# Attention with gated experts: a new order of the work on every engine, with K2 projected first and the banks dealt anew

## The diff under test

The same instructions, with the same shapes, are issued in another order on TensorE, VectorE, ScalarE and GpSimd, and the 14 uses are dealt anew to the three banks. K2 of the next batch is projected first in a step instead of fourth. Variance and rsqrt guess of K1 move from the start of a step to the end of the one before. On ScalarE, the float16 copies of Q, K1 and K0 go between the second and the third exponential of their group, and those of K2 ahead of its group. On GpSimd, `context_low` (y_lo) goes ahead of `low(n, "K1")`, the copy of the dca keys behind the affine part of K2, and `xb` ahead of the affine part of K0. On TensorE, three products (`mix`, `queries`, K1) are cut into two halves, of which the first runs ahead of the third score tile of its group. Lines that begin with "-" or "+" are removed or added; "..." marks what is left out.

```diff
-BANK_OF = {"V0": 0, "V1": 1, "cT": 2, "K2": 0, "V2": 1, "mt1": 1,
+BANK_OF = {"K2": 0, "V0": 1, "cT": 2, "V1": 0, "V2": 1, "mt1": 0,
            "Wo": 2, "xT": 0, "K0": 1, "mt2": 2, "Q": 0, "mt3": 2,
            "K1": 1, "mt0": 2}
...
 # VectorE
                     if st.c:
                         maxima(st.b, 1, 2, 4)
                     if st.a:
-                        head_var(n, "K1")
+                        add_bias(st, n, "K2")
                     if st.c:
                         shifts(st.b, 1)
                     if st.e:
                         row_stats(m, st.parity)
+                    if st.a:
+                        head_var(n, "K2")
                     if st.d:
                         low_rows(st, "cT", c_lo, c_hi, s["c_hi_ready"], st.b)
-                    if st.a:
-                        add_bias(st, n, "K2")
...
                         context(st.b, 0)
-                    if st.a:
-                        head_var(n, "K2")
...
                         maxima(n, 1, 0, 2)
+                    if st.e:
+                        head_var(m, "K1")
...
 # ScalarE
-                def exps(b, g):
+                def exps(b, g, tiles):
...
                     if st.c:
-                        exps(st.b, 0)
+                        exps(st.b, 0, (0, 1))
                     if st.a:
                         high(n, "Q")
+                    if st.c:
+                        exps(st.b, 0, (2,))
+                    if st.a:
+                        square(st, n, "K2")
                         values(st, "V0")
-                        guess(n, "K1")
-                        values(st, "V1")
                     if st.d:
                         high_rows(st, "cT", c_hi, s["c_hi_ready"])
                     if st.a:
+                        guess(n, "K2")
+                        values(st, "V1")
+                    if st.e:
+                        row_center(m, st.parity)
+                    if st.a:
                         values(st, "V2")
                     if st.e:
-                        row_center(m, st.parity)
                         context_high(m, st.parity)
                         row_guess(m)
                     if st.c:
                         shift_rows(st, "mt1", 1)
-                    if st.a:
-                        square(st, n, "K2")
-
-                    if st.c:
-                        exps(st.b, 1)
+
+                    if st.c:
+                        exps(st.b, 1, (0, 1))
                     if st.a:
                         high(n, "K1")
-                        guess(n, "K2")
+                    if st.c:
+                        exps(st.b, 1, (2,))
...
-                    if st.c:
-                        exps(st.b, 2)
                     if st.a:
                         high(n, "K2")
+                    if st.c:
+                        exps(st.b, 2, (0, 1, 2))
                     if st.e:
                         guess(m, "K0")
...
                         square(st, m, "K1")
+                        guess(m, "K1")
...
 # GpSimd
                     if st.a:
                         low(n, "Q")
-
+                        affine(n, "K1")
+                    if st.e:
+                        context_low(m, st.parity)
+                    if st.a:
+                        low(n, "K1")
+                        affine(n, "K2")
                         ng.tensor_copy(kT[npar][:, :, MAIN:W],
                                        kdT[:, :, one(n, DCA)]).then_inc(s["kd_copied"], 1)
-                        affine(n, "K1")
-
-                    if st.a:
-                        low(n, "K1")
-                    if st.e:
-                        context_low(m, st.parity)
-                    if st.a:
-                        affine(n, "K2")
-
-                    if st.a:
                         low(n, "K2")
...
 # TensorE
                         tops(st.b, st.parity, 1, 2, 4)
+                    if st.a:
+                        project(st, "K2")
                     if st.c:
                         scores(st, 0, (2,))
                     if st.a:
                         project(st, "V0")
-                        project(st, "V1")
                     if st.d:
                         pe.wait_ge(s["ctx_ready"], st.b * NG)
                         turn_rows(st, "cT", ctxn[:, :, :].rearrange("t h d -> t (h d)"))
                     if st.a:
-                        project(st, "K2")
+                        project(st, "V1")
                         project(st, "V2")
...
                         tops(st.b, st.parity, 2, 2, 4)
+                    if st.d:
+                        mix(st, 0)
+                    if st.c:
                         scores(st, 1, (2,))
                     if st.d:
-                        wait_free(pe, st, "Wo")
...
+                        mix(st, 1)
```

More of the change, by code:

```diff
@@ L873, in shift_rows @@
                                   ACT.Copy, scale=-1.0 / UNIT).then_inc(w_free[st.bank(use)], 1)
-                def exps(b, g):
+                def exps(b, g, tiles):
                     at_least(act, s["pv_ready"], b * NG + (g - 1))
-                    for k in range(3):
+                    for k in tiles:
                         n = b * (3 * NG) + (3 * g + k)
@@ L942, in body @@
                     if st.c:
-                        exps(st.b, 3)
+                        exps(st.b, 3, (0, 1))
                     if st.e:
                         high(m, "K0")
+                    if st.c:
+                        exps(st.b, 3, (2,))
+                    if st.e:
                         guess(m, "Q")
@@ L999, in body @@
                         low(n, "Q")
-                        ng.tensor_copy(kT[npar][:, :, MAIN:W],
-                                       kdT[:, :, one(n, DCA)]).then_inc(s["kd_copied"], 1)
                         affine(n, "K1")
-                    if st.a:
-                        low(n, "K1")
                     if st.e:
@@ L1009, in body @@
                     if st.a:
+                        low(n, "K1")
                         affine(n, "K2")
-                    if st.a:
+                        ng.tensor_copy(kT[npar][:, :, MAIN:W],
+                                       kdT[:, :, one(n, DCA)]).then_inc(s["kd_copied"], 1)
                         low(n, "K2")
-                    if st.e:
-                        affine(m, "K0")
-                    if st.a:
                         at_least(pool, s["x1_ready"], st.b)
@@ L1023, in body @@
                     if st.e:
+                        affine(m, "K0")
                         low(m, "K0")
@@ L1040, in _, with three @@
                 nt = nc.tensor
-                def three(dst, m, left, right, depth, cols):
+                def three(dst, m, left, right, depth, cols, half=None):
                     parts = [(k, i, j) for k in range(depth) for i, j in ((0, 0), (0, 1), (1, 0))]
+                    mid = len(parts) // 2
                     for n, (k, i, j) in enumerate(parts):
+                        if half is not None and (n >= mid) != (half == 1):
+                            continue
                         last = nt.matmul(dst, left[i][:, k, cols[0]:cols[0] + m], right[j][:, k, :],
@@ L1056, in turn_rows, with project, queries, mix @@
                     last.then_inc(w_ready[st.bank(use)], 1)
-                def project(st, tile):
+                def project(st, tile, half=None):
                     k = int(tile[1])
-                    wait_free(pe, st, tile)
-                    three(work[st.bank(tile)][0:ROWS[k], :], ROWS[k], (y_hi, y_lo), w["w" + tile[0].lower()], KK,
-                          (FIRST_KEY[k],)).then_inc(w_ready[st.bank(tile)], 1)
+                    if half != 1:
+                        wait_free(pe, st, tile)
+                    last = three(work[st.bank(tile)][0:ROWS[k], :], ROWS[k], (y_hi, y_lo), w["w" + tile[0].lower()],
+                                 KK, (FIRST_KEY[k],), half)
+                    if half != 0:
+                        last.then_inc(w_ready[st.bank(tile)], 1)
+                def queries(st, half):
+                    if half == 0:
+                        assert st.bank("Q") == st.bank("xT")
+                        wait_free(pe, st, "Q")
+                        pe.wait_ge(s["x_hi_ready"], st.b + 3)
+                    last = three(work[st.bank("Q")][0:T, :], T, (x_hi, x_lo), w["wq"], KC, (0,), half)
+                    if half == 1:
+                        last.then_inc(w_ready[st.bank("Q")], 1)
+                def mix(st, half):
+                    if half == 0:
+                        assert st.bank("Wo") == st.bank("cT")
+                        wait_free(pe, st, "Wo")
+                        pe.wait_ge(s["c_hi_ready"], st.b)
+                    last = three(work[st.bank("Wo")][0:T, :], T, (c_hi, c_lo), w["wo"], KC, (0,), half)
+                    if half == 1:
+                        last.then_inc(w_ready[st.bank("Wo")], 1)
                 def tops(b, par, g, lo, up):
```

(8 more changed lines are left out.)

## The computation

```python
# x: 16 x 112 x 512, ctx: 16 x 375 x 256, 16 heads of 32; the last 16 context rows have weights of their own (dca)
xq = layernorm(x)
q  = head_ln(xq @ Wq + bq)                       # layer norm over the 32 columns of each head
k, v = head_ln(y_main @ Wk + bk), y_main @ Wv + bv
kd, vd = head_ln(y_dca @ Wkd + bkd), y_dca @ Wvd + bvd
ctx = softmax(q k^T * SCALE) v + softmax(q kd^T * SCALE) vd
x = x + tanh(g_xattn) * (ctx @ Wo + bo)
x = x + tanh(g_ffn) * expert(layernorm(x))       # one of two experts for each token
```

## Where the time went without the edit

| | |
|---|---|
| time, median of 3 runs (lowest to highest) | 933.91 us (931.33 to 934.06) |
| profiled execution: its own time, its span | 933.53 us, 931.6 us |
| busy share of the span: TensorE, VectorE, GpSimd, ScalarE | 84%, 61%, 53%, 44% |
| mean granted TensorE clock | 0.912 of full speed |
| attention part, by the instructions of its lines | about 104 to 694 us |

### Its profile

One profiled execution on the slowest core, in us unless ns is written; L12 is line 12 of the kernel. 1 busy time (PEld: TensorE's weight loads), 2 busy tenths in 40 slices (PEclk: granted clock), 3 DMA queues, 4 the chain that ended last, 5 costly groups with the idle time before them and its releaser, 6 DMA issues. The chain is left out here.

```text
span 931.6 us, 15916 instructions
## 1 busy us (share of the span) xinstructions
PE 777.9 (84%) x4808; PEld 605.0 (65%) x4808; DVE 564.9 (61%) x1242; ACT 413.7 (44%) x835; POOL 497.0 (53%) x701
## 2 busy tenths in 40 slices
PE   3343779899899899899999998997964699999997
PEld 2132457677677677677776767776654487888885
DVE  6942446666766566566657665665626855655652
ACT  3233456465555565564554555654323322222221
POOL 1437866767777667767676777675013212333210
PEclk9766799999999999999998999999955699999999
DMA  8242323334334243333343342423007201111100
GB/s 240 90 127 57 84 55 73 84 66 102 78 68 101 52 94 81 70 74 84 62 101 78 68 100 53 92 59 73 12 21 249 90 12 40 41 40 41 34 23 34
DMA packets 149815, 69.95 MB, mean 75 GB/s; under 512 B 133678, under 2 KB 137774, under 8 KB 149776
## 3 DMA queue, kind: packets, MB, share of 16 engines
q1 hardware_dynamic: 147376, 62.11, 28.5%
q0 software_dynamic: 2400, 7.34, 2.3%
HBM read 29.82 MB, written 8.68 MB: 41 GB/s over the span
## 5 line engine op out<-in xcount | busy, mean ns | idle before, releaser
L707 DVE TENSOR_REDUCE peak<-top 112x24 f32<-112x384 f32 x256 | 130.8, 551 | 143.1 <-PE top L1069 142.8
L880 ACT ACTIVATE p<-score 128x448 f32<-128x448 f32 x192 | 97.6, 543 | 112.6 <-PE score L1086 111.3
L986 POOL TENSOR_TENSOR stack_k<-t_ka,stack_k 128x512 f16<-128x512 f32 (+1 forms) x48 | 55.9, 1165 | 109.7 <-ACT stack_k L849 109.7
L1100 PE MATMUL pv_acc<-v_last,p 128*112 128x66 f32 x512 | 101.8, 281 | 1.5 <-ACT p L880 0.6
L1100 PE MATMUL pv_acc<-v_mid,p 119*112 119x33 f32 x512 | 93.5, 265 | 0.0
L1069 PE MATMUL top<-kT,qT 128*112 128x384 f16 x256 | 73.2, 363 | 23.8 <-DMA kT<-stack_k 21.8
L1333 POOL DMA_INDIRECT out<-x_tile,index x15 | 16.0, 1065 | 132.0 <-DVE x_tile L1414 132.0
L1100 PE MATMUL pv_acc<-v_first,p 128*112 128x33 f32 x512 | 85.8, 250 | 0.0
L1553 PE MATMUL hidden<-up_split,xt_hi 128*128 (+1 forms) x240 | 79.2, 412 | 5.9 <-DVE down_split L1356 4.3
L1100 PEld LDWEIGHTS pv_acc<-v_last,p 128*112 128x112 f32 x512 | 71.4, 179 | 14.3 <-issue 13.5
L1569 PE MATMUL result<-down_split,h_hi 128*128 (+1 forms) x240 | 76.6, 400 | 1.1 <-DVE h_lo L1407 1.1
(11 more groups left out here) (243 smaller groups left out, 1913.6 us busy)
## 6 DMA issues: line engine op xcount, KB each, us to landing
y_raw<-in_ctxT SPq DMA_DIRECT2D x16, 375.0 KB, 3.4
x_raw<-in_x SPq DMA_DIRECT2D x16, 224.0 KB, 2.9
x_scratch<-x SPq DMA_DIRECT2D x16, 224.0 KB, 3.2
w_raw<-in_W0aT SPq DMA_DIRECT2D x3, 512.0 KB, 6.9
w_more<-in_W0bT SPq DMA_DIRECT2D x3, 512.0 KB, 6.5
vd_scratch<-vd SPq DMA_DIRECT2D x1, 1056.0 KB, 5.9
v_last<-vd_scratch SPq DMA_DIRECT2D x16, 66.0 KB, 2.1
raw_wo<-in_Wo SPq DMA_DIRECT2D x1, 1024.0 KB, 9.1
```

The lines of the kernel that those rows point to most:

```text
L707: nv.tensor_reduce(peak[:, g % 2, 0:W // SEG, h], top[h % 2][0:T, 0:W].rearrange("t (s k) -> t s k", k=SEG), AX.X, ALU.max)\
L880: ns.activation(p[g % 2][k][:, :], score[(3 * g + k) % 2][:, 0:G * T], ACT.Exp, scale=SCALE).then_inc(s["exp_ready"], 1)
L986: ng.tensor_tensor(stacks[tile][0:m, :, at:at + HD], heads(ka[0:m, :]), stacks[tile][0:m, :, 0:HD], ALU.subtract).then_inc(s["low_ready"], 1)
L1100: last = nt.matmul(pv[0:T, h * VW:h * VW + width], p[g % 2][k][0:USED[k], cols], v[st.parity][0:USED[k], G * g + h, :], start=k == 2, stop ...
```

## On the chip

Change in run time: -7.1%.

| | before | after |
|---|---|---|
| time, median (lowest to highest) | 933.98 us (931.33 to 934.75) | 867.47 us (864.43 to 871.36) |
| ratio after to before, 95% interval | | 0.9295 (0.9253 to 0.9336) |
| profiled execution: its own time, its span | 933.53 us, 931.6 us | 864.43 us, 862.7 us |
| mean granted TensorE clock | 0.912 | 0.938 |
| a step, mean (13 steps each, from one turn of `ctxn` on TensorE to the next) | 36.69 us | 32.27 us |

The change made the kernel 66 us faster, twice the 32 us that were forecast. From the last routing mask to the end, which is the experts' part, the spans are 238.9 and 238.5 us: all of the gain lies ahead of that. The 13 steps at 4.42 us are 57 of the 69 us by which the two spans differ; what lies ahead of them is 8.6 us shorter, and the two last steps are 3.5 us shorter together.

The account below looks back on a forecast made before the run. TensorE was taken to bound the attention part, so only its waits could be saved: of 40.9 us in three recurring waits 32 were taken as gained, 934 - 32 = 902 us, range 892 to 920.

Parts of the forecast that it names:

- the 32 us that were forecast: Attention part: the gain taken from 40.9 us of recurring TensorE waits, bringing 934 us to 902 us.
- TensorE sets the pace, and three waits of it can go: Attention part: TensorE busy 32.45 of a 35.6 us step; waits for y_lo, transposed keys and V2's copy, together 40.9 us.
- the first and third wait: TensorE in attention: K0's projection waiting for y_lo, 18.2 us, and a transposed shift waiting for V2's copy, 5.8 us.
- The affine part of K2 ends near 19 us into the step, and its copies go ahead of the exponentials: K2 projected first: affine ends near 350 instead of 352.68, copies precede group 2's exponentials, transpose issued about 3.5 us earlier.
- The step shortens only by what TensorE waits, and of 40.9 us of waits 32 are gained: Attention steps: work amount stays, so only waits count; the rest stays in first and last steps or returns as waits.
- the products between the score tiles: TensorE in attention: products placed between score tiles also cover short waits for exponentials; no size given.
- Strongest way to slower: ScalarE: K2's copies delay exponentials some 2 to 3 us in each of 14 steps, about 945 us; slower by over 0.3%: 0.07.
- y_lo's place: GpSimd: y_lo put ahead of K1's low part ends near 342 instead of 347.40, so K0's wait, 18.2 us, goes.

## Afterwards

### Why the prediction had the direction and the mechanism, and half of the size

The main cause of the gain is that TensorE, which paces the attention part, no longer stands idle: 3.1 us in a full-clock step of 35.6 us before, 0.5 us in one of 32.3 us after. From the first top products to the last routing mask its idle time fell by 37.5 us, of the 64.6 us that this stretch got shorter. The kernel went from 934.0 to 867.5 us, ratio 0.9295 (0.9253 to 0.9336).

*TensorE sets the pace, and three waits of it can go.* Right. The projection of K0 waited for y_lo (the low part of the context rows, which GpSimd makes), the first top products for the transposed keys, a shift for V2's copy; together 40.9 us in the attention part before, and none of the three is left in that stretch after. With K2 first, y_lo first and the banks dealt anew, and all else on TensorE and ScalarE as before, the kernel took 899.6 us, a ratio of 0.961 or 36.5 us, with the first and third wait gone.

*The affine part of K2 ends near 19 us into the step, and its copies go ahead of the exponentials.* Right: it ended after 18.9 us. The wait for the keys goes with the copies: with them behind the exponentials and K2 still projected first, that wait stayed at 1.0 us a step; with them ahead and K2 projected where it was, it went.

*The step shortens only by what TensorE waits, and of 40.9 us of waits 32 are gained.* This is the step that failed: of the 4.42 us that the mean step lost, waits are 2.66 us, and the other two terms were put at nothing.

First, the clock was left out. The sum was made from one step of 35.6 us at full granted clock, as if it were the usual one; the mean of 13 steps was 36.7 us, and 10 of the 13 had a granted clock of 0.91 or 0.95. That is 1.1 us a step, some 14 us over 13 steps, and it came back whole: after, 13 steps in a row had 1.00. It was TensorE's idle time in its waits that had brought the clock down: with the waits for y_lo and for the keys both filled by throwaway products, 11 of 13 steps had the full clock and the kernel was 0.9% faster, in spite of more work. In 8 of 10 cases the clock fell from its upper level, 2.4 GHz, to 1.2 GHz 0.2 to 1.7 us after the end of the wait for the keys. The Trainium skill (TensorE: Matmul & The Clock Gate, section "A second HAM failure mode: psum-queue depth-cycling") reports a kernel in which short idle times between groups of products are frequent enough that the clock goes back and forth between its two levels; the trace here shows the same, with ten half-clock stretches of 3.4 us between 150 and 590 us before and none in the 13 steps after.

Second, the products between the score tiles were named but given no value; TensorE's busy time at full clock fell from 32.45 to 31.8 us, by 0.64 us a step, 8 us over 13, with the same products. Most of that comes with those products and ScalarE's new order: put alone into the kernel before, they gave a busy time of 32.05 us in a full-clock step; K2 first, y_lo first and the new banks alone gave 32.35 us. From the first score tile of group 0 to the next projection it was 1.19 us before (0.11 us of it a wait); after, the same score tiles and top products take 0.59 and 0.19 us, apart from each other. That a good part of the 0.64 us lies there is read from the two traces; it was not tried by itself.

Third, and smaller, some 9 us were taken off for what would stay or return as new waits; the idle time fell by 37.5 us, which is 3.4 us less than 40.9.

*Strongest way to slower: K2's copies hold the exponentials, about 945 us.* The mechanism is real. The forecast named the products between the tiles as a cover for short waits, but did not set them against this one. With the change complete but the products taken out from between the score tiles, the exponentials started 1.4 to 2 us late, TensorE waited 1.50 and 1.05 us for them in two groups of a step, 12 of 13 steps were below the full clock, and the kernel took 951.8 us (ratio 1.0176). The 1.4 us of products between the tiles cover just these waits. The opposite case shows the same: those products and the copies ahead of the exponentials, put into the kernel before, gave 938.5 us (ratio 1.0015), because K2's affine part was not ready earlier (17.6 us after the turn of `ctxn` in a full-clock step, with and without them). On top of K2 first and y_lo first they are worth 30 us: per step 1.0 us of the wait for the keys, 0.8 us of clock and about 0.5 us of TensorE's busy time.

*y_lo's place.* Moved alone in the kernel before, it gained 12 us (ratio 0.987): its wait went, but that for the keys stayed, and the clock with it. Put back in the kernel after, it cost 38 us (907.7 us): its own wait came back with 1.0 us a step, K2's affine part ended 21.1 instead of 18.9 us into the step, and a shift came 0.6 us late. A part is worth what the rest lets it be.

What stays open: why the wait for the keys was followed by a lower clock and that for y_lo, of the same length, was not. The idle time of a step does not tell it. With K2 first, y_lo first and the new banks alone, TensorE idled 1.3 to 1.6 us a step and 9 of 13 steps were below the full clock. With the two waits filled in the kernel before, it idled 1.2 to 1.3 us in most steps and 11 of 13 kept the full clock. Nor is it the wait for the keys alone: with the products and copies alone moved, and no wait for the keys, TensorE waited 0.9 us for y_lo and twice 0.75 us for ScalarE's exponentials and a shift, and each second step had 0.87 to 0.95. What stays open as well: of the 27 us by which TensorE's busy time fell from the first top products to the last routing mask, the 13 steps account for 14 us by the clock and 8 us at full clock; the rest, some 5 us, lies outside them and was not split.

### What to carry to other kernels

Price a paced loop by its mean step and read the granted clock of several steps: where the steps differ by clock, a recurring wait of the pacing engine can cost its length and the clock behind it; throwaway products put into it tell, and here taking all such waits away gave both back. When other work is put ahead of what the pacing engine needs next, give that engine a product of its own of at least that length to do meanwhile; without such a product that order lost time here, and without an earlier start of the work put ahead the two together gave nothing. Try an order in halves before summing its parts: here one half gave 36 us, the other none, and both together 66.

### What the runs showed of the hardware that was not expected

In steps in which TensorE was busy for 92% of the time (33.9 of 36.9 us), and whose longest wait was about 1.2 us, the clock fell to half for 3.4 us; before the change that cost 1.3 us in such a step (36.9 against 35.6 us). It did not go by the length of a wait alone: that for the keys, 1.0 us, was followed by such falls, K0's, 1.2 us, was not. Nor did it go by the idle time of a step: with K2 first, y_lo first and the new banks alone, TensorE idled 1.3 to 1.6 us a step and 9 of 13 steps had such a fall; with y_lo put back into the kernel after, its full-clock steps idled 2.1 to 2.5 us, and 4 of 13 steps had one.
